# Four tiles rather than two in each step of a sparse expert stage, with the stage's rows kept in an older buffer

## The chip, the cores and the metric

The kernel runs on one core of a Trainium2 chip. The metric is the device time of one execution in microseconds (us). Three runs of the kernel before took 706.16, 703.55 and 699.71 us; the median is 703.55. The core has five engines with instruction streams of their own, which meet only by semaphores: TensorE (PE), VectorE (DVE), ScalarE (ACT), GpSimd (POOL) and SyncE (SP, which issues DMAs).

## The reference

One decoder layer over 32 sequences of 128 rows of 128 numbers: a gated recurrence, an attention over a context of 77 rows, and a sparse feed-forward layer, each with a residual and a layer norm. Only the last layer is touched here. In the reference each of its 16 experts is computed for every row and weighted by a gate that is zero for all but the row's four best experts:

```python
logits = hidden_states @ router_w + router_b
probs = jax.nn.softmax(logits, axis=-1)
topw, topi = jax.lax.top_k(probs, K)            # K = 4 of E = 16
topw = topw / jnp.sum(topw, axis=-1, keepdims=True)
combine = jnp.sum(jax.nn.one_hot(topi, E) * topw[..., None], axis=2)
...
    hmid = jax.nn.gelu(x @ w1e + b1e, approximate=False)     # 128 -> 256
    return (acc + (hmid @ w2e + b2e) * ce[:, None], None)    # 256 -> 128
...
x = _layernorm(x + _L0_ffn_ref(x, ...), axis=-1)
```

## The kernel before, in words

The kernel computes only the four experts that a row needs. It has three stages, one behind the other on most engines.

**The first two thirds** (to about 414 us) do recurrence, attention and routing, batch by batch. In it ACT writes exponentials into `Ex` (two buffers of 77 partitions x 3 x 512 numbers, line 97), which PE reads for the attention. At its end POOL scatters each row four times, with its gate weight, into `xs` in the chip's memory, sorted by expert (L619). The rows of one expert fill whole tiles of 128 rows; at most 143 tiles (`NT`) in all. Tables on DVE (`tile_row`, `tile_col`) tell for each tile where in `xs` it begins and which expert's weights it wants. The tables of the first 48 tiles (`EARLY_TILES`) are made early, those of the other 96 at the start of the next stage (`last_counts`, `tiles_left`, `late_tables`).

**The expert stage** goes over the tiles in steps of `PAIR` = 2; there are `NP` = 72 steps, in rounds of `XR` = 12. Step m works like this, each part on its engine, in the order in which the engine's program is written:

- SP, `load` (L386 loads the registers, L391 issues): one DMA per tile, 128 rows of `xs` into one of 12 slots of `xin`. From the second round on it waits until the scatters of the step 12 earlier are done with the slot.
- PE, `turn_in` (L991): turns the rows of each tile by a transpose into a bank (`psX`). This runs `LEAD_X` = 4 steps ahead.
- ACT, `turned` (L1337): copies the turned rows from the bank to `xinT`, one instruction per step.
- PE, `hidden` (L1002): the first layer, `xinT` against the weights in `wcur`, into a bank `psH`; `LEAD_W` = 2 steps ahead. Two matmuls a tile; each appears in the trace as two.
- ACT, `hidden` (L1346): gelu with bias into `hid`, two instructions a tile; behind them (L1351) the second bias times the gate weight, one a tile.
- PE, `outputs` (L1012): the second layer, into a bank `psY3`.
- DVE, `results_out` (L1909): `yout` = result times gate weight plus bias, one instruction a tile.
- DVE, `expert_weights` (L1897 loads registers with the tiles' experts, L1899 copies): copies each tile's weights (642 numbers a partition) from `wall`, where all experts lie, into a slot of `wcur`. There are `WR` = 4 slots, so this is for step m + 4, and it waits until the result of step m is written.
- POOL, `results_to_rows` (L646): one indirect DMA per tile, which scatters the 128 result rows into `ys`.

So PE's program in a steady step m reads: turn step m + 4, first layer of m + 2, second layer of m. DVE's reads: result rows of m, weights for m + 4. The buffers between engines are two deep (`psX`, `xinT`, `psH`, `hid`, `psY3`), four deep (`wcur`, `yout`) and twelve deep (`xin`), counted in steps.

At the start of the stage SP issues the loads of round 0, then waits for `pads_known` (the count of rows per expert) and writes padding rows (L291), then issues the loads of the other early round, then waits for the late tables. DVE first makes four steps of weight copies, then the counts and late tables, then the first result. PE makes the count by one matmul (L1026) behind the first two turns.

**The last stage** (from about 669 us) reads `ys` back, adds up four rows each and normalizes.

## Time and profile before

| what | value |
|---|---|
| profiled execution, device time | 706.16 us |
| its span in the trace | 704.4 us |
| median of three runs | 703.55 us |
| busy share of the span: PE, DVE, ACT, POOL | 76%, 63%, 59%, 56% |
| mean granted clock of TensorE | 0.869 of full speed |
| expert stage, by first weight copies and last scatter | about 414.6 to 668.6 us |

The profile is of one execution, which took 706.16 us; its trace spans 704.4, and 1.8 lie around it. Busy time is summed over the whole span, though only the expert stage is changed; so the rows below are mostly taken from stretches of that stage. A releaser ("<-") is what ended the idle time before an instruction. Ends of matmuls are modelled in the trace.

### The profile page before, as it was taken

The numbers are of one execution on the slowest core, as the hardware profiler recorded it, in microseconds if no ns is written. First come the engines' busy times: TensorE is split into PE (matmuls) and PEld (weight loads), VectorE is DVE, ScalarE is ACT, GpSimd is POOL, SyncE is SP. The second block draws the span as 40 slices with busy tenths as digits, with TensorE's granted clock in tenths as the row PEclk, the third lists the DMA queues.
The fourth block names the chain that finished last, engine by engine and source line by source line (L and its number), as shares of the span: only waits on it lengthen the run. The fifth ranks groups of instructions, "written<-read, shape, count | busy, mean of one in ns | idle before, by whom it ended". The sixth has DMA issues, their size and how long they took to land.

```text
span 704.4 us, 16483 instructions
## 1 busy us (share of the span) xinstructions
PE 537.9 (76%) x4188; PEld 428.0 (61%) x4188; DVE 441.6 (63%) x1601; ACT 417.6 (59%) x1223; POOL 392.1 (56%) x492
## 2 busy tenths in 40 slices
PE   5878888799888788778978456666677778777696
PEld 2565666566666566555755346655667777677464
DVE  6799997678767666666675676544444444435246
ACT  5688995477556555555564334656556666546427
POOL 6768543012556555555565667656565566667622
PEclk9899999798969987988696558999998888899899
DMA  6000101122222222222128445332222222221097
GB/s 195 23 25 17 40 2 28 30 48 58 75 71 74 73 69 66 74 68 65 54 64 226 127 120 146 107 87 76 76 75 78 74 73 78 78 69 51 16 331 267
DMA packets 86502, 59.42 MB, mean 84 GB/s; under 512 B 39052, under 2 KB 76946, under 8 KB 86192
## 3 DMA queue, kind: packets, MB, share of 16 engines
q1 hardware_dynamic: 76624, 41.33, 21.5%
q0 software_dynamic: 8672, 16.93, 7.2%
q10 hardware_dynamic: 1152, 0.53, 0.3%
q8 instruction: 22, 0.36, 0.2%
q14 instruction: 32, 0.26, 0.1%
HBM read 32.32 MB, written 23.22 MB: 79 GB/s over the span
## 4 chain that ended last, share of the span: by engine, by line
PE 32%; issue 16%; DVE 13%; another core or an unknown queue 4%; DMA 4%; DVEq 2%; ACT 2%; POOL 2%; SPq 1%; POOLq 1%; ACTq 0%
PE bank L1002 8%; PE bank L1012 7%; PE bank L786 4%; DMA yin<-ys 3%; PE bank L803 3%; DVE mx L1643 2%; DVE wcur L1899 2%; DVEq L1897 2%; PE bank L812 2%; DVE yout L1909 2%; PE bank L915 1%; POOL bd L597 1%; PE bank L824 1%; PE bank L991 1%
## 5 line engine op out<-in xcount | busy, mean ns | idle before, releaser
L646 POOL DMA_INDIRECT ys<-yout,xin x143 | 148.9, 1041 | 88.4 <-issue 45.2
L619 POOL DMA_INDIRECT xs<-xrow,slots x128 | 128.2, 1001 | 78.2 <-DVE mx L1643 36.3
L1002 PE MATMUL bank<-xinT,wcur 128*128 128x128 f32 x572 | 92.4, 312 | 54.3 <-DVE wcur L1899 36.9
L1002 PEld LDWEIGHTS bank<-xinT,wcur 128*128 128x128 f32 x572 | 80.9, 218 | 66.3 <-ACT xinT L1337 33.9
L1346 ACT ACTIVATE hid<-bank,wcur 128x128 f32<-128x128 f32 x286 | 82.2, 378 | 53.2 <-PE bank L1012 35.1
L1899 DVE COPY wcur<-wall 128x642 f32 x143 | 68.1, 518 | 56.0 <-DVE yout L1909 38.4
L1643 DVE TENSOR_REDUCE mx<-bank 128x4 f16<-128x308 f32 x128 | 61.1, 477 | 51.2 <-PE bank L786 32.4
L1909 DVE SCALAR_TENSOR_TENSOR yout<-bank,xin,wcur 128x128 f32<-128x128 f32 x143 | 43.3, 344 | 74.0 <-PE bank L1012 49.2
L1012 PE MATMUL bank<-wcur,hid 128*128 128x128 f32 x572 | 83.7, 295 | 1.3 <-ACT hid L1346 1.3
L1233 ACT ACTIVATE Ex<-bank 77x512 f32<-77x512 f32 x128 | 74.3, 587 | 14.9 <-PE bank L803 9.5
L1012 PEld LDWEIGHTS bank<-wcur,hid 128*128 128x128 f32 x572 | 78.3, 212 | 1.7 <-ACT hid L1346 1.6
L786 PE MATMUL bank<-bd,qs 97*128 97x308 f16 x128 | 43.2, 337 | 34.3 <-POOL bd L597 18.7
L597 POOL TENSOR_TENSOR bd<-src,bmask 101x308 f16<-101x308 f16 x32 | 22.3, 697 | 80.2 <-DVE w L1650 51.7
L803 PE MATMUL bank<-qs,bd 101*77 101x128 f16 x512 | 57.5, 247 | 1.8 <-ACT qs L1227 1.8
L786 PEld LDWEIGHTS bank<-bd,qs 97*128 97x128 f16 x128 | 14.9, 117 | 70.2 <-issue 48.6
L1337 ACT ACTIVATE xinT<-bank 128x256 f32<-128x256 f32 x72 | 28.1, 391 | 48.4 <-PE bank L1002 30.4
L803 PEld LDWEIGHTS bank<-qs,bd 101*77 101x77 f16 x512 | 49.6, 136 | 5.8 <-ACT qs L1227 2.4
L1351 ACT ACTIVATE wcur<-wcur,xin 128x128 f32<-128x128 f32 x143 | 51.2, 426 | 0.0
L812 PE MATMUL bank<-Ex,w 77*32 77x512 f32 x256 | 45.5, 716 | 0.7 <-issue 0.2
L991 PE MATMUL bank<-ident,xin 128*128 128x128 f32 x143 | 30.1, 294 | 11.8 <-ACT xinT L1337 10.2
L824 PE MATMUL bank<-ident,outT 128*128 128x128 f32 x128 | 26.3, 343 | 3.8 <-issue 3.8
L1239 ACT ACTIVATE outT<-bank 128x512 f32<-128x512 f32 x32 | 19.1, 598 | 15.4 <-PE bank L812 8.4
(243 smaller groups left out, 1210.7 us busy)
## 6 DMA issues: line engine op xcount, KB each, us to landing
xin<-xs SPq DMA_DIRECT2D x143, 65.0 KB
yin<-ys SPq DMA_DIRECT2D x16, 512.0 KB
qs<-qtrip SPq DMA_DIRECT2D x96, 32.0 KB
ys<-yout,xin POOLq DMA_INDIRECT x143
xTg<-xT_dram SPq DMA_DIRECT2D x8, 256.0 KB, 2.9
X<-x_dram SPq DMA_DIRECT2D x1, 2048.0 KB, 9.0
x1s<-X SPq DMA_DIRECT2D x32, 64.0 KB
qtrip<-qhl SPq DMA_DIRECT2D x32, 64.0 KB
```

The source lines that it names most:

```text
L619: pool.indirect_dma_start(words, bass.IndirectOffsetOnAxis(ap=slots[p][:, r:r + 1], axis=0), xrow[p][:, r, 0:RW], None).then_inc(s(f"scatt ...
L646: pool.indirect_dma_start(ys, bass.IndirectOffsetOnAxis(ap=xin[d][:, j, E:E + 1].bitcast(U32), axis=0), yout[d % WR][:, j, :], None, bound ...
L786: pe.matmul(psL1[:, 0:QD * C], qs[p][0:MASK + 1, j, :], bd[p][0:MASK + 1, :, :].rearrange("p h c -> p (h c)"), start=True, stop=True).then ...
L803: mm = pe.matmul(psL2[j % 2][0:C, h * T:(h + 1) * T], bd[p][0:TOPS, h, :], qs[p][0:TOPS, j, :], start=True, stop=True)
L812: mm = pe.matmul(psV[32 * j:32 * j + 32, :], w9[p][:, :], Ex[p % 2][:, j, :], start=True, stop=True)
L1002: mm = pe.matmul(psH[d % 2][:, (j * NI + c) * P:(j * NI + c + 1) * P], wcur[d % WR][:, j, c * P:(c + 1) * P], xinT[d % 2][:, j * P:(j + 1) ...
L1012: mm = pe.matmul(psY3[d % 2][:, j * E:(j + 1) * E], hid[d % 2][:, j, c, :], wcur[d % WR][:, j, I + c * E:I + (c + 1) * E], start=(c == 0), ...
L1233: act.activation(Ex[p % 2][:, j, :], psL2[j % 2][0:C, :], ACT.Exp).then_inc(s("E_ready"), 1)
L1346: ins = act.activation(hid[d % 2][:, j, c, :], psH[d % 2][:, (j * NI + c) * P:(j * NI + c + 1) * P], ACT.Gelu, bias=wcur[d % WR][:, j, 2 * ...
L1643: dve.tensor_reduce(mx16[p % 2][:, j, 1:1 + QD], psL1[:, 0:QD * C].rearrange("p (h c) -> p h c", c=C), AX.X, ALU.max).then_inc(s("mx_ready ...
L1899: ins = dve.tensor_copy(wcur[d % WR][:, j, :], wrow[:, bass.ds(dve.snap(col[j], min_val=0, max_val=(NE - 1) * WROW), WROW)])
L1909: ins = dve.scalar_tensor_tensor(yout[d % WR][:, j, :], psY3[d % 2][:, j * E:(j + 1) * E], xin[d][:, j, E + 1:RW], wcur[d % WR][:, j, 2 * ...
```

## The change

A step takes four tiles rather than two (`PAIR` = 4): 36 steps, in three rounds of 12 instead of six. The leads stay at four and two steps, the buffers at two, four and twelve steps; so each holds twice the tiles. The 48 early tiles are one round now, not two.

What a step needs in banks grows: the first layer's results of four tiles take two banks (`psH`, four banks in all), so `psY3` moves up to banks 6 and 7, and the counts (`psC`) lie in bank 7, which the second layer of step 1 writes too. So that layer first waits for `pads_known`, which DVE signals when it has read the counts.

The first-layer rows of the expert stage get no buffers of their own. `Ex` becomes 128 partitions high; `xinT` is its third row of 512, `hid` its first two. In the program listings and the trace of the changed kernel both therefore read `Ex`.

```diff
@@ -94,7 +94,8 @@
...
         mx16 = [sb(f"mx16{p}", [P, NQ, 1 + QD], F16) for p in range(2)]
-        Ex = [sb(f"Ex{p}", [C, NQ, QD * T]) for p in range(2)]
+        Ex_all = [sb(f"Ex{p}", [P, NQ, QD * T]) for p in range(2)]
+        Ex = [t[0:C, :, :] for t in Ex_all]
         rden = sb("rden", [P, NH])
@@ -116,7 +117,7 @@
...
         NT = N_TOK * TOP // P + NE - 1
-        PAIR = 2
+        PAIR = 4
         NP = (NT + PAIR - 1) // PAIR
@@ -209,8 +210,9 @@
...
         xin = [expert_part(f"xin{p}", [P, PAIR, RW]) for p in range(XR)]
-        xinT = [expert_part(f"xinT{p}", [P, PAIR * P]) for p in range(2)]
-        hid = [expert_part(f"hid{p}", [P, PAIR, NI, P]) for p in range(2)]
+        assert NQ >= 3 and QD * T == PAIR * P and 2 * QD * T == PAIR * NI * P
+        xinT = [t[:, 2, :] for t in Ex_all]
+        hid = [t[:, 0:2, :].rearrange("p a (j c r) -> p (a j) c r", c=NI, r=P) for t in Ex_all]
         yout = [expert_part(f"yout{p}", [P, PAIR, E]) for p in range(WR)]
@@ -978,7 +980,7 @@
...
-            psX, psH, psY3, psC = banks[0:2], banks[2:4], banks[4:6], banks[6]
+            psX, psH, psY3, psC = banks[0:2], banks[2:6], banks[6:8], banks[7]
             pe.wait_ge(s("E_ready"), NQ * B)
@@ -999,12 +1001,14 @@
...
                     for c in range(NI):
-                        mm = pe.matmul(psH[d % 2][:, (j * NI + c) * P:(j * NI + c + 1) * P], wcur[d % WR][:, j, c * P:(c + 1) * P], xinT[d % 2][:, j * P:(j + 1) * P], start=True, stop=True)
+                        mm = pe.matmul(psH[2 * (d % 2) + j // 2][:, (j % 2 * NI + c) * P:(j % 2 * NI + c + 1) * P], wcur[d % WR][:, j, c * P:(c + 1) * P], xinT[d % 2][:, j * P:(j + 1) * P], start=True, stop=True)
                 mm.then_inc(s("hid_ps"), 1)
...
                 pe.wait_ge(s("hid_ready"), m + 1)
+                if isinstance(m, int) and m == 1:
+                    pe.wait_ge(s("pads_known"), 1)
                 if not (isinstance(m, int) and m < 2):
@@ -1323,7 +1327,7 @@
...
-            psX, psH = banks[0:2], banks[2:4]
+            psX, psH = banks[0:2], banks[2:6]
             act.wait_ge(s("gates0"), 1)
@@ -1343,7 +1347,7 @@
...
                     for c in range(NI):
-                        ins = act.activation(hid[d % 2][:, j, c, :], psH[d % 2][:, (j * NI + c) * P:(j * NI + c + 1) * P], ACT.Gelu,
+                        ins = act.activation(hid[d % 2][:, j, c, :], psH[2 * (d % 2) + j // 2][:, (j % 2 * NI + c) * P:(j % 2 * NI + c + 1) * P], ACT.Gelu,
                                              bias=wcur[d % WR][:, j, 2 * I + c:2 * I + c + 1])
@@ -1850,7 +1854,7 @@
...
-            psC = banks[6]
+            psC = banks[7]
@@ -1885,7 +1889,7 @@
...
-            psY3 = banks[4:6]
+            psY3 = banks[6:8]
             wrow = wall[:, :, :].rearrange("p e w -> p (e w)")
```

The number of instructions per tile stays, except for register loads, the copies of turned rows and the waits, which come once a step. The order of the parts stays as well; each is twice as long. On DVE a steady step of before, result rows and weight copies for the step four later (ISA rows set an address from a register):

```order
L1909 SCALAR_TENSOR_TENSOR yout<-bank,xin,wcur 128x128 x2
L1897 TENSOR_LOAD tile_col
L1899 ISA
L1899 COPY wcur<-wall 128x642
L1899 ISA
L1899 COPY wcur<-wall 128x642
```

The same place of the changed kernel:

```order
L1913 SCALAR_TENSOR_TENSOR yout<-bank,xin,wcur 128x128 x4
L1901 TENSOR_LOAD tile_col
L1903 ISA
L1903 COPY wcur<-wall 128x642
L1903 ISA
L1903 COPY wcur<-wall 128x642
L1903 ISA
L1903 COPY wcur<-wall 128x642
L1903 ISA
L1903 COPY wcur<-wall 128x642
```

One register load now stands between four result rows and four copies. On PE the start of the stage in the kernel before: turns of steps 0 and 1, the counts (L1026), and on to the second layers of steps 0 and 1 (L1012):

```order
L991 MATMUL bank<-ident,xin 128x128 x4
L1026 MATMUL bank<-before,ones 128x16
L1002 MATMUL bank<-xinT,wcur 128x128 x4
L991 MATMUL bank<-ident,xin 128x128 x2
L1002 MATMUL bank<-xinT,wcur 128x128 x4
L1012 MATMUL bank<-wcur,hid 128x128 x4
L991 MATMUL bank<-ident,xin 128x128 x4
L1002 MATMUL bank<-xinT,wcur 128x128 x4
L991 MATMUL bank<-ident,xin 128x128 x2
L1002 MATMUL bank<-xinT,wcur 128x128 x4
L1012 MATMUL bank<-wcur,hid 128x128 x4
```

And of the changed kernel:

```order
L993 MATMUL bank<-ident,xin 128x128 x8
L1030 MATMUL bank<-before,ones 128x16
L1004 MATMUL bank<-Ex,wcur 128x128 x8
L993 MATMUL bank<-ident,xin 128x128 x4
L1004 MATMUL bank<-Ex,wcur 128x128 x8
L1016 MATMUL bank<-wcur,Ex 128x128 x8
L993 MATMUL bank<-ident,xin 128x128 x8
L1004 MATMUL bank<-Ex,wcur 128x128 x8
L993 MATMUL bank<-ident,xin 128x128 x4
L1004 MATMUL bank<-Ex,wcur 128x128 x8
L1016 MATMUL bank<-wcur,Ex 128x128 x8
```

The counts now stand behind eight turned tiles instead of four, and the second layer of step 1, the last row of each piece, behind the turns of 24 tiles instead of 12.

## Rows read from the trace of the kernel before

**Rows 1.** Busy time by stretch: start:end, length, engines (instructions), clock, DMA share, GB/s.

```profile
414.60:453.20 38.60, 26.30 (x171) 23.47 (x171) 25.14 (x54) 20.43 (x69) 27.36 (x25) 0.83 0.47 124
453.20:638.00 184.80, 135.61 (x980) 125.19 (x981) 83.65 (x222) 109.99 (x384) 113.14 (x110) 0.91 0.28 76
638.00:668.60 30.60, 21.89 (x144) 19.32 (x144) 11.69 (x32) 16.01 (x52) 21.76 (x21) 0.89 0.10 31
```

**Rows 2.** Groups by line, 453.2 to 668.6: count, busy, mean ns, idle before.

```profile
L646 POOL DMA_INDIRECT ys<-yout,xin x131 | 135.6, 1035 | 81.6 <-issue 40.9 <-DVE yout L1909 40.6
...
L1899 DVE COPY wcur<-wall 128x642 f32 x122 | 58.3, 518 | 50.0 <-DVE yout L1909 36.1 <-issue 13.8
L1909 DVE SCALAR_TENSOR_TENSOR yout<-bank,xin,wcur 128x128 f32<-128x128 f32 x129 | 39.1, 343 | 67.1 <-PE bank L1012 45.9 <-remote 15.1 <-issue 6.0
```

**Rows 3.** Waits, 453 to 638: engine, line, waited for: total us, times, longest.

```profile
POOL ys L646 <- DVE yout L1909: 37.6, 23, 2.7
DVE yout L1909 <- PE bank L1012: 36.7, 20, 3.0
...
DVE wcur L1899 <- DVE yout L1909: 33.9, 41, 1.0
PE bank L1002 <- DVE wcur L1899: 31.0, 15, 3.3
ACT hid L1346 <- PE bank L1012: 28.1, 22, 3.2
```

**Rows 4.** Chain of work that ended last, 570 to 582: start, us, what.

```profile
571.35 1.13 PE bank L1002 x8
572.48 0.89 PE bank L1012 x8
573.37 0.22 PE bank L991 x2
...
578.19 2.01 PE bank L1002 x8
580.20 1.64 PE bank L1012 x8
```

**Rows 5.** Timeline of DVE in the same stretch: start, us, what, [idle before].

```profile
575.76 0.61 DVE L1909 SCALAR_TENSOR_TENSOR yout<-bank,xin,wcur 128x128 f32<-128x128 f32 x2 [2.22 <-PE bank L1012]
577.19 0.90 DVE L1899 COPY wcur<-wall 128x642 f32 x2 [0.82 <-DVE yout L1909]
```

**Rows 6.** Two stretches side by side, columns of rows 1: the granted clock.

```profile
564.58:567.99 3.41, 2.99 (x14) 3.02 (x15) 1.74 (x5) 1.97 (x7) 2.50 (x4) 0.50 0.25 73
567.99:578.23 10.24, 7.20 (x61) 6.58 (x60) 4.93 (x13) 6.51 (x24) 5.82 (x6) 1.00 0.30 82
```

**Rows 7.** Timeline of POOL, its scatters near the end of the stage.

```profile
657.30 0.98 POOL L646 DMA_INDIRECT ys<-yout,xin  x1 [0.30 <-issue]
...
667.61 0.98 POOL L646 DMA_INDIRECT ys<-yout,xin  x1 [0.30 <-issue]
```

**Rows 8.** Groups by line on the page, whole span: ACT.

```profile
L1346 ACT ACTIVATE hid<-bank,wcur 128x128 f32<-128x128 f32 x286 | 82.2, 378 | 53.2 <-PE bank L1012 35.1
...
L1351 ACT ACTIVATE wcur<-wcur,xin 128x128 f32<-128x128 f32 x143 | 51.2, 426 | 0.0
...
L1239 ACT ACTIVATE outT<-bank 128x512 f32<-128x512 f32 x32 | 19.1, 598 | 15.4 <-PE bank L812 8.4
```

**Rows 9.** Timeline of DVE at the start of the stage.

```profile
416.13 2.58 DVE L1899 COPY wcur<-wall 128x642 f32 x6 [0.35 <-issue]
...
430.56 0.61 DVE L1909 SCALAR_TENSOR_TENSOR yout<-bank,xin,wcur 128x128 f32<-128x128 f32 x2 [0.24 <-issue]
...
434.38 0.61 DVE L1909 SCALAR_TENSOR_TENSOR yout<-bank,xin,wcur 128x128 f32<-128x128 f32 x2 [1.62 <-remote]
```

**Rows 10.** Timeline of SP's queue at the start: first loads and pads.

```profile
411.45 24.95 SPq L391 DMA_DIRECT2D xin<-xs  x24
436.93 6.10 SPq L291 DMA_DIRECT2D xs<-pad  x8
```

## The prediction

> **What bounds the kernel now.** I read the busy time by stage first. The expert stage runs from about 414.6 to 668.6 us; its two steady stretches, 453.2 to 638 and 638 to 668.6, carry 110 and 21 scatters of result tiles on POOL, one scatter per tile [rows 1]. That is 184.80 / 110 = 1.68 us a tile, then 30.60 / 21 = 1.46, together 215.4 / 131 = 1.644. Only this stage changes, so the question is what sets 1.64 us a tile.
>
> Then the grouped lines of the same stretch. A scatter takes 1.035 us on POOL [rows 2], and with work waiting the next starts 0.30 later [rows 7]: 1.335 a tile, the lowest pace POOL allows. So POOL is not the bound for some 0.3 us of every tile. PE, in the chain of work at full clock, needs for a pair of tiles 1.13 for the first layer (L1002), 0.89 for the second (L1012) and 0.22 for turning the rows of a coming pair (L991): 2.24, or 1.12 a tile [rows 4]. DVE per tile has 58.3 / 122 = 0.48 of weight copies and 39.1 / 129 = 0.30 of result rows [rows 2], and 0.82 per step between the two, where it waits for its own result and loads the registers that address the copies [rows 5]: 2 x 0.78 + 0.82 = 2.38 a pair. No engine fills 3.29 us a pair.
>
> The waits say why. POOL waits for result rows 23 times (37.6 us); DVE waits 20 times for the second layer (36.7); and PE's first layer waits 15 times for weight copies (31.0) [rows 3]. These are one ring: second layer of step d, result rows of d, weight copies for d+4, first layer of d+4. From the end of a second layer PE has T, H, O, T (turn, first layer, second layer, turn) before it needs those copies: 0.22 + 1.13 + 0.89 + 0.22 = 2.46 a pair. The hand-off on DVE takes 0.61 + 0.82 + 0.96 = 2.39, and 0.1 to start PE: no slack. So whenever a result is told late, all of PE stops. In the chain a second layer ends at 573.37 by the profile, but DVE starts on it only at 575.76, 2.4 late; the copies for the step in question end at 578.09, and PE starts again at 578.19 [rows 4, 5], after 2.30 idle. Then it is slow: the first layer takes 2.01 instead of 1.13, the second 1.64 instead of 0.89. The granted clock shows this: 0.50 in a stretch of 3.41 us and 1.00 in the 10.24 behind it [rows 6]; that is 1.2 and 2.4 GHz. So a cycle of 13.65 us loses about 2.3 to the stop and 3.41 / 2 = 1.7 to the clock. Four pairs need 8.96, and 8.96 + 4.0 = 12.96 is close to the 13.2 that they take. I don't know why results are told late; in the profile's rows PE's ends are modelled.
>
> **The change, term by term.** *Work per tile:* the same matmuls, gelus, scatters and loads; none saved. *DVE's fixed part:* 0.82 per four tiles, not per two: the step is 4 x 0.78 + 0.82 = 3.94 [rows 2, 5]. *The slack:* T, H, O, T doubles to 4.92, the hand-off becomes 3.94 + 0.1 = 4.04, so a result may come 0.9 late at no cost. *ACT:* the turned copy becomes one 128x512 piece. The trace has an ACT copy of that shape out of a bank, 0.598; with 82.2 / 286 = 0.287 of busy time per gelu and 51.2 / 143 = 0.358 per scaled bias row [rows 8], eight and four of them, a step is 0.60 + 2.30 + 1.43 = 4.33. *POOL:* 4 x 1.335 = 5.34. So PE 4.48, DVE 3.94, ACT 4.33 all lie under POOL's 5.34.
>
> *The stall that is left.* A release 2.4 late cost a stop of 2.3; with 0.9 of slack it costs about 1.5. I keep the clock's 1.7 whole, since I can't say that a shorter stop avoids it. If such a release comes once per 13.65 us, PE works 13.65 - 1.5 - 1.7 = 10.45, or 9.3 tiles: 1.46 a tile. If it comes once per eight tiles: (8.96 + 3.2) / 8 = 1.52. I take 1.50 while rows are still loaded. In the last 12 steps nothing is loaded any more (a load runs 12 steps ahead), and there the pace before was 1.46 rather than 1.68 [rows 1]. These are 47 tiles now instead of 23; they should run at POOL's 1.335.
>
> *Start.* Sixteen weight copies stand ahead of the tables and the first result instead of eight: 8 x 0.43 = 3.4 us, the first result rows at about 434 instead of 430.56, but four tiles at once, where the second pair came at 434.38 before [rows 9]. The first loads go out at 24.95 / 24 = 1.04 a tile [rows 10], below every pace above. SP now sends 48 before it pads rows, not 24; the eight pads (6.10) and the next loads come about 25 us later. Step 12's rows are wanted when step 8 runs, at about 453 + 20 x 1.5 = 483; the loads begin at about 470. Cover 13 us; if it were gone, PE would stop once for what is missing. The new wait for `pads_known` ahead of the second layer of step 1 (a bank is shared with the counts) holds PE until about 423 (the copies end at 418.71 now, and 3.4 later then); ahead of that layer stand turns of 24 tiles, whose loads go out until 411.45 + 24 x 1.04 = 436: nothing. I put the start at 0, with 2 us either way.
>
> *Moved storage:* the first layer's rows in the store of exponentials, the same instructions from another address; and PE reads the store for the last time, in its own order, ahead of the first turn of the stage. Nothing, since the trace has no price by address.
>
> *End:* the last result is followed by three scatters instead of one; that is inside a count at POOL's pace.
>
> **Sum.** 84 tiles x 1.50 + 47 x 1.335 = 126.0 + 62.7 = 188.7 instead of 215.4: -26.7. The profiled execution took 706.16 (span 704.4), so 679.5; the median of the three runs, 703.55, is 2.6 lower: 676.9, I say 677. Bounds of the pace: POOL's 131 x 1.335 = 174.9, -40.5, 663; and no gain, 703.5, with 2 us for the start 705.5. For the unknown lateness between these I am nearer to the lower end, because DVE's 0.82 and the slack are arithmetic.
>
> **Rivals.** (1) *POOL paces all of it*: the slack takes in every late release, the clock stays up, 1.335 a tile: 663. For it: all other engines have at least 0.86 us of room a step. Against: 2.4 is more than 0.9.
>
> (2) *The lateness belongs to the work, and nothing is won*: a result is told late by twice as much where a step has twice the matmuls, and the clock falls as often per tile. Then 1.64 stays: 703 to 705. For it: DVE's wait of 2.4 is behind PE's modelled end [rows 4, 5], and nothing in the trace shows PE's true end. The Trainium skill (Perfetto Trace Analysis, "Per-instruction lifecycle: what the profiler-reported window actually captures") says the same, that TensorE's reported end is estimated from the instruction rather than observed; if the missing time is real work, this rival holds, and the trace can't refute it. Against: stretches without loads ran at 1.46 with the same matmuls [rows 1].
>
> (3) *Slower, by the clock*: a step is twice as long, so when PE does stop, what follows at 1.2 GHz is a first and a second layer of four tiles, 2 x (2.01 + 1.64 + 0.22) = 7.74 a step [rows 4], 1.94 a tile, well over POOL's pace. With a share s of steps slow, (1 - s) x 5.34 + s x 7.74 = 6.58 (today's four tiles) gives s = 0.52: from about half the steps on, the change loses. At three quarters the step is 7.14, 131 x 1.785 = 233.8, +18.4: 722. For it: each slow stretch in the trace begins behind a stop of PE [rows 4, 6], and POOL's pace alone would leave PE 0.86 us idle per step, in one piece. Against: today the slow stretch is 3.41 of 13.65, a quarter, with more idle time per tile than forecast. The Trainium skill speaks against this change too: TensorE: Matmul & The Clock Gate, "HAM oscillation — how this bites in real kernels", tells of bursts of matmuls with long waits between them, whose clock falls in every wait, so that each burst starts slow. By that rule each step would start slow and rival 3 would hold; the trace of before agrees in the one stop quoted.
>
> **How the numbers follow.** My forecast has 0.50, with a range of its own of 667 to 692; rival 1 has 0.22, rival 2 0.17, rival 3 0.11. One per cent, about what a measurement of this kernel can tell from no change, is 696.5 and 710.6. Faster: forecast and rival 1, 0.72. Same: nearly all of rival 2, 0.16. Slower: rival 3 and a little of rival 2, 0.12. The range 660 to 705 leaves out rival 3, the edge of rival 2 and something below POOL's pace (scatters 0.05 shorter), about 0.19.
>
> **What would show it.** Right: scatters back to back, 0.30 apart, through the last 47 tiles; DVE with some 3.9 us of work per step; waits of the first layer for weight copies well under 31 us; the stage over at about 642. Rival 1: scatters 0.30 apart from 460 on. Rival 2: result rows as late or later behind PE's modelled ends, per tile. Rival 3: a granted clock below 0.8 in the stage, first layers of four tiles at 4 us. The start is wrong if the thirteenth step waits for its loads. My number is wrong above all if the frequency of late releases changes with the number of matmuls in a step.

## The result, and the profile after

The changed kernel takes 695.69 us in the median (690.44 to 701.68), the kernel before, run beside it on the same chip, 702.04 (699.70 to 706.16). The ratio is 0.9904, with a 95% interval of 0.9871 to 0.9937: 6.4 us less, not the 26.7 of the sum. Repeated later it was 0.9945 (0.9895 to 0.9996; 695.67 against 700.50). The profiled execution took 698.84 us, 7.3 less than the 706.16 of before. The ratios in this text are those on record for the fast runs of both kernels, so they are not quotients of the medians.

(One correction to the description ahead: the store of exponentials holds four rows of 512 columns per buffer, not three. Nothing in the sum hangs on it.)

The busy time by stretch, columns as in [rows 1]; the second and third row are the 84 and the 47 tiles of the sum:

```profile
409.20:450.00 40.80, 33.95 (x228) 31.46 (x229) 28.89 (x66) 25.18 (x81) 28.09 (x26) 0.80 0.55 140
450.00:588.00 138.00, 106.26 (x759) 97.96 (x758) 61.26 (x170) 80.83 (x274) 86.87 (x84) 0.89 0.31 83
588.00:661.00 73.00, 52.10 (x319) 44.60 (x317) 24.07 (x70) 33.17 (x112) 46.56 (x47) 0.84 0.12 37
```

138.00 / 84 = 1.643 us a tile, where 1.50 was forecast, and 73.00 / 47 = 1.553, where 1.335 was. Together 211.0 for the 131 tiles: before they took 215.4 [rows 1], the sum had 188.7. So of the 7.3 us between the two profiled executions 4.4 are here. The rest: the expert stage begins 5.4 earlier (409.2 against 414.6), its start costs 2.2 more (40.8 against 38.6), and the end 0.3 (36.1 from the last row's stretch to the end of the span, against 35.8). The earlier beginning is no term of the sum, for the change alters no instruction ahead of this stage, and it comes and goes: the first weight copy starts at 404.9 to 411.6 in the fifteen traces with a step of four (mean 408.2) and at 407.4 to 415.3 in the five with a step of two (mean 413.0). The means differ by 4.8, the ranges overlap; what makes it so, no run here tells, and it may be a good part of the 6.4. How much of the gain lies in the stage itself is not settled either: from the first weight copy to the last scatter it takes 251.9 us here and 252.4 in a repeat, and 253.7 and 260.1 in the kernel before.

The page's groups that answer to [rows 2] and [rows 8] (busy us, mean ns, idle before and what ended most of it):

```profile
L648 POOL DMA_INDIRECT ys<-yout,xin x143 | 147.0, 1028 | 86.9 <-issue 45.4
L1350 ACT ACTIVATE Ex<-bank,wcur 128x128 f32<-128x128 f32 x286 | 78.4, 406 | 59.0 <-remote 42.6
L1913 DVE SCALAR_TENSOR_TENSOR yout<-bank,xin,wcur 128x128 f32<-128x128 f32 x143 | 40.1, 342 | 109.5 <-remote 87.8
L1903 DVE COPY wcur<-wall 128x642 f32 x143 | 63.4, 506 | 17.4 <-DVE yout L1913 8.7
```

Every piece of work costs about what it did (a gelu's mean is 406 ns instead of 378 [rows 8], though their busy time in all is 78.4 instead of 82.2). What is new is who is waited for. The waits from 450 to 640 (total us, times, longest), beside [rows 3]:

```profile
DVE yout L1913 <- remote: 71.8, 13, 6.7
...
ACT Ex L1350 <- remote: 35.7, 9, 5.2
POOL ys L648 <- DVE yout L1913: 31.9, 12, 3.8
ACT Ex L1341 <- remote: 29.1, 8, 6.0
...
PE bank L1004 <- DVE wcur L1903: 10.0, 5, 2.8
```

PE waits for weight copies 10.0 us instead of 31.0: there the slack works. But DVE, and ACT with it, now wait up to 6.7 us for "remote". That is the view's word for a releaser which it finds in no engine's rows at that time. DVE and ACT wait here for PE's semaphores, so it means that PE's signal came long after the modelled end of the matmul that sends it. The three timelines of one such event show it. PE (start, us, what, idle before):

```profile
480.78 1.95 PE L1016 MATMUL bank<-wcur,Ex 128*128 128x128 f32 x16
482.57 0.60 PE L993 MATMUL bank<-ident,xin 128*128 128x128 f32 x4
483.00 1.95 PE L1004 MATMUL bank<-Ex,wcur 128*128 128x128 f32 x16
484.79 0.94 PE L1016 MATMUL bank<-wcur,Ex 128*128 128x128 f32 x7
486.11 0.48 PE L1016 MATMUL bank<-wcur,Ex 128*128 128x128 f32 x2 [0.37 <-issue]
487.53 0.48 PE L1016 MATMUL bank<-wcur,Ex 128*128 128x128 f32 x2 [0.94 <-issue]
488.25 0.27 PE L1016 MATMUL bank<-wcur,Ex 128*128 128x128 f32 x1 [0.24 <-issue]
488.98 0.69 PE L1016 MATMUL bank<-wcur,Ex 128*128 128x128 f32 x4 [0.47 <-issue]
```

DVE and ACT, which take PE's results (result rows; gelu):

```profile
487.58 1.13 DVE L1913 SCALAR_TENSOR_TENSOR yout<-bank,xin,wcur 128x128 f32<-128x128 f32 x4 [5.35 <-remote]
...
490.86 1.11 DVE L1913 SCALAR_TENSOR_TENSOR yout<-bank,xin,wcur 128x128 f32<-128x128 f32 x4
...
501.06 1.13 DVE L1913 SCALAR_TENSOR_TENSOR yout<-bank,xin,wcur 128x128 f32<-128x128 f32 x4 [6.71 <-remote]
```

```profile
487.64 2.18 ACT L1350 ACTIVATE Ex<-bank,wcur 128x128 f32<-128x128 f32 x8 [4.46 <-remote]
...
501.12 2.18 ACT L1350 ACTIVATE Ex<-bank,wcur 128x128 f32<-128x128 f32 x8 [5.16 <-remote]
```

POOL's scatters at the same time:

```profile
477.44 1.09 POOL L648 DMA_INDIRECT ys<-yout,xin  x1 [3.01 <-DVE yout L1913]
...
486.85 0.99 POOL L648 DMA_INDIRECT ys<-yout,xin  x1 [0.30 <-issue]
489.56 1.09 POOL L648 DMA_INDIRECT ys<-yout,xin  x1 [1.72 <-issue]
...
498.97 0.99 POOL L648 DMA_INDIRECT ys<-yout,xin  x1 [0.30 <-issue]
503.04 1.09 POOL L648 DMA_INDIRECT ys<-yout,xin  x1 [3.08 <-DVE yout L1913]
```

The second layer that begins at 480.78 ends at 482.73 by the model. PE's semaphore event for it stands at 487.55, and DVE (its result rows) and ACT (whose gelu writes over the rows that this layer read) start on it at 487.58 and 487.64, 4.85 and 4.91 after the modelled end. PE's rows go on for 27 more matmuls without a gap, then trickle, two and one at a time, with nothing that they wait for. It all comes loose when POOL's run of eight scatters, mostly 1.29 us from start to start, is at its end (the last one lasts from 486.85 to 487.84). The next run ends at 499.96, and at 501.06 and 501.12 DVE and ACT start again, within 0.06 us of each other; DVE had been idle for 6.71 us. The layer that they waited for ended at 496.27 by the model (494.32 and 1.95), 4.8 earlier. Then two steps' results are out, eight more scatters follow, and POOL has been dry for 3.08. Eight scatters and such a dry spell make 503.04 - 489.56 = 13.48 us, 1.69 a tile. Four pairs took 13.2 before. The rhythm is the same, and this is where the expected gain went.

The trace of before has the same sign on a smaller scale. The result that [rows 5] shows coming at 575.76 came when a run of four scatters had just ended (573.97 and 0.98 make 574.95), and POOL was then dry for 2.36:

```profile
573.97 0.98 POOL L646 DMA_INDIRECT ys<-yout,xin  x1 [0.30 <-issue]
577.31 1.22 POOL L646 DMA_INDIRECT ys<-yout,xin  x1 [2.36 <-DVE yout L1909]
```

### The profile page after: what moved, and what is told of

Its sections match the earlier page's. It is cut to its first block, busy times and chain, and to the rows that moved or that the text cites. A ratio compares the mean times of both kernels' runs of the same rounds, so it can differ in the third digit from the quotient of the medians.

```text
span 697.1 us, 15825 instructions
## 1 busy us (share of the span) xinstructions
PE 536.2 (77%) x4188; PEld 427.7 (61%) x4188; DVE 434.9 (62%) x1600; ACT 409.6 (59%) x1187; POOL 391.2 (56%) x492
## 4 chain that ended last, share of the span: by engine, by line
PE 29%; DVE 14%; issue 11%; another core or an unknown queue 11%; DMA 4%; POOL 3%; ACT 3%; DVEq 2%; SPq 1%; POOLq 1%; ACTq 0%
PE bank L1004 7%; PE bank L1016 6%; PE bank L788 4%; DMA yin<-ys 3%; PE bank L805 3%; DVE wcur L1903 3%; DVE yout L1913 2%; DVE mx L1647 2%; PE bank L917 2%; PE bank L993 2%; POOL bd L599 2%; PE bank L826 1%; DMA xs<-xrow,slots 1%; POOL ys L648 1%
## 5 line engine op out<-in xcount | busy, mean ns | idle before, releaser
L1350 ACT ACTIVATE Ex<-bank,wcur 128x128 f32<-128x128 f32 x286 | 78.4, 406 | 59.0 <-remote 42.6
L1004 PE MATMUL bank<-Ex,wcur 128*128 128x128 f32 x572 | 89.9, 313 | 21.6 <-issue 11.2
L1016 PE MATMUL bank<-wcur,Ex 128*128 128x128 f32 x572 | 84.3, 296 | 22.3 <-issue 16.9
L1004 PEld LDWEIGHTS bank<-Ex,wcur 128*128 128x128 f32 x572 | 81.9, 224 | 29.9 <-issue 29.6
L1016 PEld LDWEIGHTS bank<-wcur,Ex 128*128 128x128 f32 x572 | 76.9, 211 | 26.2 <-issue 20.1
L1903 DVE COPY wcur<-wall 128x642 f32 x143 | 63.4, 506 | 17.4 <-DVE yout L1913 8.7
L1355 ACT ACTIVATE wcur<-wcur,xin 128x128 f32<-128x128 f32 x143 | 47.9, 469 | 0.0
L1341 ACT ACTIVATE Ex<-bank 128x512 f32<-128x512 f32 (+1 forms) x36 | 22.2, 618 | 41.7 <-remote 34.8
L993 PE MATMUL bank<-ident,xin 128*128 128x128 f32 x143 | 25.6, 294 | 13.1 <-issue 9.0
L1652 DVE TENSOR_SCALAR src<-bank,thr,mult 5x77 f16<-5x77 f32 x32 | 11.9, 372 | 26.5 <-remote 15.9
```

What stands on the lines that cost most here:

```text
L1004: mm = pe.matmul(psH[2 * (d % 2) + j // 2][:, (j % 2 * NI + c) * P:(j % 2 * NI + c + 1) * P], wcur[d % WR][:, j, c * P:(c + 1) * P], xinT[ ...
L1016: mm = pe.matmul(psY3[d % 2][:, j * E:(j + 1) * E], hid[d % 2][:, j, c, :], wcur[d % WR][:, j, I + c * E:I + (c + 1) * E], start=(c == 0), ...
L1350: ins = act.activation(hid[d % 2][:, j, c, :], psH[2 * (d % 2) + j // 2][:, (j % 2 * NI + c) * P:(j % 2 * NI + c + 1) * P], ACT.Gelu, bias ...
L1355: ins = act.activation(b2, b2, ACT.Copy, scale=xin[d % XR][:, j, E + 1:RW])
L1903: ins = dve.tensor_copy(wcur[d % WR][:, j, :], wrow[:, bass.ds(dve.snap(col[j], min_val=0, max_val=(NE - 1) * WROW), WROW)])
```

## The experiments

The theory after this reading: **while POOL issues scatters without a break, PE's results are held back**, and come when the run ends. The rivals: the lateness is PE's own work, told in proportion to the matmuls (rival 2); it is the traffic, of loads or of result rows, rather than POOL's issuing; it is the clock. Runs without a ratio beside them are one execution each.

**Half the scatters**, with the step of four and with the step of two. The last stage reads an input of the same size in place of the rows that are now missing.

```diff
-                for j in range(tiles_of(m)):
+                for j in range(0, tiles_of(m), 2):
                     pool.indirect_dma_start(ys, ...)
```

> The changed kernel with every second scatter of result rows left out on POOL (tiles 0 and 2 of a step are scattered, 1 and 3 are not; the last stage reads the input in place of the rows it would get back). PE, ACT, DVE and the loads do all their work. Theory A (PE's results are told late because POOL scatters without a pause): POOL is now busy 2.6 us of a step, late results of 4 to 6 us vanish or fall below 1.5 us, and the pace goes from 1.69 us a tile to what PE, ACT and DVE need, 1.15 to 1.3; the stage from the first result rows to the last scatter takes 165 to 190 us instead of 233. Theory B (the lateness belongs to PE's own work or clock): results stay 4 to 6 us late and the stage takes 220 to 235. Theory C (the loads do it): no change while loads run, 1.6 to 1.7 a tile over the first 96 tiles.

> The same cut made in the kernel before: of each pair of tiles only the first is scattered. Theory A: the late results vanish here too, and the pace goes from 1.64 to about 1.25 us a tile (hand-off on DVE 2.49 a pair, PE 2.24 to 2.46), the stage about 175 to 190 us instead of 238; then the step of four tiles has its hand-off hidden and is the faster of the two by up to 0.1 a tile. Theories B and C: about 1.6 a tile, stage 225 to 240.

Measured: 609.34 us with the step of four, 634.61 with that of two. Busy time by stretch of the first and of the second, with the same matmuls per tile as ever:

```profile
450.00:550.00 100.00, 99.75 (x883) 98.54 (x883) 70.02 (x200) 92.78 (x322) 51.45 (x50) 1.00 0.37 94
```

```profile
450.00:550.00 100.00, 94.51 (x760) 85.64 (x760) 63.18 (x170) 84.24 (x297) 44.78 (x42) 1.00 0.33 86
```

PE is busy throughout, at a granted clock of 1.00, and needs 1.02 to 1.05 us a tile (result rows over tiles 12 to 96). In the same stretch of the change itself it starts 552 matmuls instead of 883. Each of PE's semaphore events can be set beside the last modelled end of its line ahead of it. By that, 42 of 100 came over 2.5 us late in the changed kernel, and 2 of 85 here, both of them ahead of the first scatter of result rows, while POOL still scatters rows into `xs`. In the kernel before it is 17 of the 189 behind 430 us, at most 5.5 us late, where the changed kernel has up to 9.6: the lateness grew with the step. All this refutes rival 2's reason: the same matmuls are told in time when POOL issues less. And it separates the two steps: with the lateness gone, the step of two is held by the hand-off on DVE, in this timeline:

```profile
503.38 0.97 DVE L1899 COPY wcur<-wall 128x642 f32 x2 [0.81 <-DVE yout L1909]
504.27 0.59 DVE L1909 SCALAR_TENSOR_TENSOR yout<-bank,xin,wcur 128x128 f32<-128x128 f32 x2
505.68 0.96 DVE L1899 COPY wcur<-wall 128x642 f32 x2 [0.82 <-DVE yout L1909]
```

A step every 2.3 to 2.4 us, the 2.39 of the prediction: 1.2 a tile against 1.02. The times differ by 25.3 us, but 5.2 of that lie ahead of the stage, where the change does nothing (first weight copies at 408.88 and 414.07); the stage takes 163.0 against 182.8, so 19.8 belong to the step. That is three quarters of the gain that was forecast, and in the complete kernel the late results cover it.

**All result rows written by ACT's queue**, as plain stores to consecutive places (so the output rows stand in another order); POOL issues none.

```diff
-                    pool.indirect_dma_start(ys, ...)
+                    act.dma_start(ys[bass.ds(k * P, P), :], yout[d % WR][:, j, :])
```

> The changed kernel with POOL idle in the expert stage: the result rows of each tile are stored in one piece (not scattered to their places) by a DMA that ACT issues two steps later; the same bytes go to the same memory. Theory A in the form that POOL's issuing does it: no late results, pace 1.15 to 1.4 us a tile, set by ACT, which has 4.33 us a step and four DMA issues more. In the form that the stores' traffic does it: late results of 2 us and more stay. Theory B: 1.6 a tile as before.

Measured: 603.82 us, 1.0 a tile. Its stretch:

```profile
450.00:550.00 100.00, 100.00 (x900) 100.00 (x899) 71.35 (x203) 95.22 (x325) 0.00 (x0) 1.00 0.51 130
```

None of 105 PE results is late by over 1.65 us, and behind 430 us none by more than 0.01. So with POOL silent the modelled ends agree with the events, and what stands between the two in the other runs is a delay that the model doesn't see. More bytes move in this stretch than in the changed kernel (130 GB/s against 85), the DMA engines are busier (0.51 against 0.31), and nothing is late: it is not the amount of traffic. Whether it is POOL's issuing or that the rows go to scattered places, this run doesn't separate, for it changes both.

**One load for four tiles** from the second round on (the other three tiles keep the rows of the first; the last stage reads an input).

```diff
-                    for j in range(tiles_of(m)):
+                    for j in range(tiles_of(m) if isinstance(i, int) and i < 1 else 1):
                         sp.dma_start(xin...)
```

> The changed kernel with three of four loads of rows left out from step 12 on (PE, ACT and DVE then work on rows that lie there from earlier; the last stage reads the input in place of the rows it would get back). Theory C (loads delay the results): the pace over the middle tiles falls below 1.4. Theory A: the loads matter little; the middle tiles go at 1.57 to 1.69, as the last 47 tiles of the changed kernel do, which have no loads any more, and the stage takes 222 to 232.

Measured: 697.50 us. 1.55 to 1.70 a tile, 42 of 93 results late. Not the loads either, though the DMA engines' share fell to 0.17.

**Half-precision matmuls**, whose work for PE is much smaller; more copies and the same scatters.

```diff
+        w16 = [expert_part(f"w16{p}", [P, PAIR, 2 * I], F16) for p in range(WR)]
-        xinT = [t[:, 2, :] for t in Ex_all]
+        xinT = [t[:, 2, 0:PAIR * P // 2].bitcast(F16) for t in Ex_all]
...
```

> The changed kernel with both layers' operands in 16 bits: DVE's weight copies, ACT's copy of turned rows and gelu write 16-bit numbers; the sums stay in 32. A matmul then appears once in the trace instead of twice, 5 per tile instead of 9, and PE's work per tile falls from 1.02 to about 0.5 us. If PE's results are held back in proportion to the matmuls that finish while POOL scatters, late results fall to about half (2 to 3 us) and POOL paces the stage more often: 1.4 to 1.5 a tile, 200 to 215 us. If a result is held until POOL pauses, however few matmuls there are, the rhythm of eight scatters and a pause stays: 1.6 to 1.7 a tile, 230 us. Theory B (PE's own work): the lateness goes with the work, 1.335 a tile.

Measured: 688.98 us (the kernel before on this chip: 704.52). PE is busy for 44.6 of 100 us, at a granted clock of 0.54, and still the stage runs at 1.46, 1.55 and 1.31 a tile (tiles 12 to 48, to 96, to 142), POOL being dry 16 times (idle for over 1 us), and DVE waits for "remote" for up to 8.1 us. About half of PE's busy time per tile (44.6 us beside 65 scatters, against 78.6 beside 61) buys 4 to 11% of the pace: PE's work isn't what sets it.

**The clock** shows in the trace of the change itself. Two stretches of the changed kernel at full clock, which is 2.4 GHz:

```profile
459.90:490.60 30.70, 24.32 (x192) 21.92 (x191) 14.18 (x40) 18.25 (x64) 19.41 (x19) 1.00 0.35 95
545.20:582.80 37.60, 27.53 (x221) 25.24 (x219) 17.21 (x48) 22.46 (x78) 23.80 (x23) 1.00 0.28 77
```

30.70 / 19 = 1.62 and 37.60 / 23 = 1.63 a tile, hardly under the 1.643 with the slow stretches in it.

**Pauses on POOL.** If unbroken issuing holds PE back, a pause should let the results out. First one per step: POOL waits until its own last scatter has landed.

```diff
+                pool.wait_ge(s(f"y_out{d % WR}"), 16 * PAIR * (XR // WR * i + d // WR + 1))
```

> The changed kernel, complete, but POOL waits after each step's four scatters until they have landed before it takes the next step: at least 1.1 us of pause every four tiles, where it now pauses about 3 us every eight. Theory A: PE's results come once per step, in each pause, late by at most about 5 us, and the pace is about 5.2 + 1.2 to 1.6 = 6.4 to 6.8 us a step, 1.6 to 1.7 a tile: no slower than now although POOL waits more often. Theory B: POOL's wait adds to its work where it ran without one, the pace gets worse, 1.75 to 1.95 a tile, and the moments at which PE's results are told have no relation to POOL's pauses.

Measured: 735.22 us, slower, but in the way that the theory wants: 5 of 90 results are late, and POOL is the bound. The pace is another matter: it lies in the 1.75 to 1.95 of theory B, because a landing holds POOL for some 2.3 to 2.5 us where at least 1.1 was expected. Its timeline:

```profile
503.03 0.98 POOL L648 DMA_INDIRECT ys<-yout,xin  x1 [0.31 <-issue]
506.48 0.98 POOL L648 DMA_INDIRECT ys<-yout,xin  x1 [2.46 <-DMA ys<-yout,xin]
...
513.94 0.98 POOL L648 DMA_INDIRECT ys<-yout,xin  x1 [2.27 <-DMA ys<-yout,xin]
```

A step costs 513.94 - 506.48 = 7.46 us, 1.87 a tile. The cure costs more than the illness. So I tried shorter pauses: a small fill of a scratch tile on POOL, behind each scatter or behind every second.

```diff
...
+                    pool.memset(idle[:, :], 0.0)      # 128x4
```

> The changed kernel, complete, with a small fill of 128x4 numbers on POOL after every scatter of result rows, so that scatters stand about 1.6 us apart instead of 1.29. Theory A1 (it is the unbroken run of scatters that holds PE's results back, and any pause lets them through): late results fall below 1.5 us and POOL runs evenly, about 1.6 to 1.65 a tile, the stage as long as now (230 to 237) or a little longer although each tile costs POOL 0.35 more. Theory A2 (a pause must be long, or POOL's work itself is what counts, not its spacing): late results of 4 to 6 us stay and the stage gets longer by up to 143 x 0.35 = 50 us.

> As the run with a pause after every scatter, but after every second one: about 1.47 us a tile on POOL. Theory A1: late results fall, the stage takes 210 to 220 us instead of 233, and this kernel is faster than the changed one by 13 to 23 us. Theory A2: late results stay, the stage takes 235 to 258.

Measured: 702.66 and 699.30 us, nothing changed, because no pause was made:

```profile
503.55 1.08 POOL L649 DMA_INDIRECT ys<-yout,xin  x1 [3.01 <-DVE yout L1920]
504.63 0.33 POOL L656 MEMSET idle<- 128x4 f32 x1
504.94 0.99 POOL L649 DMA_INDIRECT ys<-yout,xin  x1
```

The fill lies in the 0.30 us that POOL leaves between two scatters anyway; they still start 1.39 apart here, as behind any dry spell, and 1.29 later in the run. These two runs say nothing on the theory. (Around each fill stand a semaphore and a wait for the fill before it, left out here.)

Larger fills, then: two of 128x512 behind every eighth scatter and behind every fourth (the edit shown), and one of 128x256 behind each.

```diff
+                    if j % 4 == 3:
+                        for r in range(2): pool.memset(outT[:, 0:512], 0.0)
...
```

> The changed kernel, complete, with two fills of 128x512 numbers on POOL (0.5 to 0.6 us each) behind the scatters of every second step: a pause from scattering of about 1.4 us every eight tiles, taken while result rows of a further step are waiting. Theory A3 (PE's results are told when POOL has stopped scattering for about 1 us, and today POOL stops only when it has nothing left): POOL then no longer runs dry for 3.1 us per eight tiles, and the cycle falls from 13.5 to about 10.4 + 1.4 = 11.8 us, 1.48 a tile; the stage 210 to 220 us instead of 233, the run 13 to 23 us faster than the changed kernel. Theory A4 (a fill on POOL holds results back as a scatter does, or the pause must be longer): 1.7 a tile or worse, the run 5 to 20 us slower than the changed kernel.

> The same two fills behind every step's four scatters: a pause of 1.4 us every four tiles. Theory A3: results are told once per step, POOL is never without work, (5.2 + 1.4) / 4 = 1.65 a tile, evenly; the stage about as long as the changed kernel's 233. Theory A4: eight scatters and a dry spell of 3 us as now, with 2.8 of fills in between: 1.9 to 2.0 a tile.

> A fill of 128x256 numbers (about 0.35 us) behind every scatter. The fills of 128x4 tried before fitted into the 0.30 us that stand between scatters anyway, which stayed 1.29 apart; this one spaces them 1.45 to 1.6 apart. If spacing alone lets results through: no late ones over 1.5 us, 1.5 to 1.6 a tile, the stage 215 to 230. If not: the rhythm of eight and a dry spell stays, 1.85 to 1.95 a tile.

Measured: 700.93 us (ratio 0.9861, 0.9823 to 0.9899), 709.07 and 695.17, with 709.05 for the kernel before on this chip. A rest per eight leaves 45 of 95 results late, and POOL dry for longer than the rest:

```profile
507.51 0.98 POOL L648 DMA_INDIRECT ys<-yout,xin  x1 [0.30 <-issue]
508.47 0.56 POOL L656 MEMSET outT<- 128x512 f32 x1
509.19 0.53 POOL L656 MEMSET outT<- 128x512 f32 x1 [0.15 <-POOL outT L656]
511.76 1.07 POOL L648 DMA_INDIRECT ys<-yout,xin  x1 [2.05 <-DVE yout L1920]
```

So theory A3's pace of 1.48 doesn't come (it is 1.83, 1.71 and 1.42 over tiles 12 to 48, to 96 and to 142), and A4's loss of 5 to 20 us doesn't either. A rest per four makes the results punctual (5 of 92 late) but costs POOL as much as it saves. Spreading it, a little behind each scatter, is best: POOL is dry only once, though 14 of 83 results are late even so, by up to 8.6 us. The next runs time that, with both steps, and with a fill half as long:

```diff
...
+                    pool.memset(outT[:, 0:256], 0.0)      # or 0:128
```

> The changed kernel with a fill of 128x256 numbers on POOL behind every scatter, as looked at once; now timed. If the spacing does it: 1.45 to 1.55 us a tile, the stage 222 to 228 us from the first result rows to the last scatter, and the run 0.970 to 0.985 of the kernel before, faster than the changed kernel's 0.990. If the one look was luck: 0.99 to 1.0.

> The same fill in the kernel before, steps of two tiles. If late results come from unbroken scatters whatever the step: they shrink here too, POOL paces both kernels at about 1.5 us a tile, and this one runs at 0.975 to 0.99 of the kernel before, the longer step adding nothing or up to 5 us. If the spacing works only with the slack of the longer step (a result 1 to 2 us late still stops PE in steps of two): 0.99 to 1.02.

> Half the fill: 128x128 numbers, 0.21 us, scatters about 1.36 apart instead of 1.5. If the spacing has to reach a certain length: late results as in the changed kernel, 1.65 a tile, ratio 0.99 to 1.0. If less spacing costs less and still lets results through: 1.40 to 1.45 a tile, the stage 205 to 215, ratio 0.955 to 0.975.

Measured against one kernel before at 706.66 us: step of four with 128x256: 689.86, ratio 0.9775 (0.9704 to 0.9845); step of two with 128x256: 694.79, 0.9809 (0.9726 to 0.9892); step of four with 128x128: 704.43, 0.9955 (0.9913 to 0.9997). POOL with 128x256, then with 128x128:

```profile
500.93 1.03 POOL L648 DMA_INDIRECT ys<-yout,xin  x1 [0.17 <-POOL outT L654]
501.95 0.34 POOL L654 MEMSET outT<- 128x256 f32 x1
502.45 0.98 POOL L648 DMA_INDIRECT ys<-yout,xin  x1 [0.17 <-POOL outT L654]
503.42 0.34 POOL L654 MEMSET outT<- 128x256 f32 x1
503.93 0.98 POOL L648 DMA_INDIRECT ys<-yout,xin  x1 [0.17 <-POOL outT L654]
```

```profile
507.92 0.98 POOL L648 DMA_INDIRECT ys<-yout,xin  x1 [0.17 <-issue]
508.89 0.24 POOL L654 MEMSET outT<- 128x128 f32 x1
511.99 0.99 POOL L648 DMA_INDIRECT ys<-yout,xin  x1 [2.87 <-DVE yout L1918]
```

Scatters mostly 1.48 apart (503.93 - 502.45; about one in four 1.7 to 1.8, where the fill meets a weight copy on DVE): 4 of 75 results late, POOL hardly ever dry. Scatters mostly 1.37 apart: 39 of 90 late, and the dry spells are back. So 0.11 us more per scatter on the engine that sets the pace makes the kernel faster. It works as well on the kernel before, and the two steps then can't be told apart (0.9775 and 0.9809, with wide intervals): in both POOL with its fill is the bound, and the hand-off's 1.2 lies below it. The step of four with the 128x256 fill beats both kernels.

**The storage alone**: the whole change, moved rows and new wait with it, but two tiles a step.

```diff
-        PAIR = 4
+        PAIR = 2
...
```

> The kernel before, steps of two tiles, with the rest of the change: the first layer's rows in the store of exponentials, the banks moved, the wait for the counts. The first stage ended 5 us earlier in every profile of a kernel with steps of four than in the two with steps of two (last scores reduced at 376 to 380 against 382). If the moved store or the banks do that, this kernel gains 4 to 7 us over the one before, without a longer step; if it comes with the longer step (code and buffers of the expert stage), this one takes as long as before, within 2 us.

Measured: 711.13 us against 709.05, ratio 0.9995 (0.9958 to 1.0032). With steps of two the storage and the wait cost nothing that shows in an interval of about 0.4% either way, so what the change does comes, as far as this shows, from the step. The first weight copy stands at 415.33 here, so the moved storage gives no sign of being what lets the stage begin earlier.

**Repeats, and the fill with half precision.**

> The kernel before once more. If the first stage's earlier end belongs to the kernels with steps of four: its last scores are reduced at 381 to 384 us and the first weight copies begin at 413 to 416, as in the three profiles with steps of two so far. If it varies from run to run by as much: anywhere from 405 to 416. The expert stage: 250 to 260 us from the first weight copies to the last scatter.

> The changed kernel once more. Expected: POOL in runs of eight or twelve scatters with dry spells of 2 to 4 us between them; 1.6 to 1.7 us a tile while rows are loaded and 1.45 to 1.6 in the last 47; from the first weight copies to the last scatter 250 to 256 us; the first weight copies anywhere from 405 to 415.

> The changed kernel with 16-bit operands in both layers (5 matmuls a tile in the trace instead of 9) and the small fill of 128x128 numbers behind every scatter, which spaces scatters about 1.4 us and gave little in 32 bits. If the results that PE finishes while POOL scatters need time in proportion to the matmuls: now the small fill is enough, 1.40 to 1.45 a tile, ratio 0.95 to 0.965. If the spacing alone counts: dry spells as with the small fill in 32 bits, 1.55 to 1.65 a tile, ratio 0.975 to 0.985, no better than 16 bits without a fill (0.978 in one look).

The repeated kernel before took 704.87 us and began the stage at 407.39, outside the 413 to 416 of the first expectation: the beginning varies from run to run. From the first weight copy to the last scatter the stage takes 251.9 and 252.4 us after, and 253.7 and 260.1 before: shorter after in both, by 2 and by 8 us. Half precision with the fill of 128x128 takes 689.96 us (0.9858, 0.9827 to 0.9889); without a fill its one run took 688.98 (0.978 of its kernel before), so this fill brings nothing visible in the time there either. In the trace it does something, for POOL is dry 5 times instead of 16; neither expectation came as written.

## Why the prediction was right or wrong

**The step that failed is "the stall that is left".** It took a result that is 2.4 us late as a given, set 0.9 of slack against it and kept 1.5. The lateness wasn't a given. It lasts as long as POOL's run of scatters does, and so with twice the tiles per step it became 4.85 and more, where 0.9 is of no use. With half the scatters the lateness is gone and the same matmuls run at 1.02 to 1.05 a tile. The prediction did say that it didn't know why results are late; the sum should then have carried "grows with the step" as an equal case. This step priced the 84 tiles at 1.50; they took 1.643.

**The last 47 tiles at 1.335** failed for the same reason. They run up to 12 scatters at a time and then stop, 1.553 a tile. That nothing is loaded any more does little, as the run with few loads shows. The quicker pace of the last stretch before, 1.46 [rows 1], was read as a matter of loads; no run here says what it was.

**The engines' needs were near.** PE was put at 1.12 a tile, and 1.00 to 1.02 appears when nothing holds it; DVE's hand-off of 2.39 a pair appears with half the scatters; its step of four, put at 3.94, takes 3.28 where it runs freely (487.58 to 490.86); POOL's 1.335 is 1.29 in a run, 1.39 behind a dry spell. **The slack was right too**: PE waits for weight copies 10.0 us instead of 31.0, and with half the scatters the step of four wins 19.8 us in the stage over the step of two. It was worked out for a ring of PE and DVE, and the ring that decides has POOL in it: no rows, no scatters; no end of the scatters, no results.

**The start** came out at +2.2 (forecast 0, 2 either way); the first result rows stand 18.4 us behind the first weight copy (409.17 to 427.59), where it was 15.7 before (414.9 to the 430.56 of [rows 9]); the second step follows at once. Part of the +2.2 is already a late result: DVE waits 6.85 us for the third step's, until 441.22. SP was through with its 48 loads and its pads at about 447. PE's first two turns wait for rows, for 1.91 and 2.20 us up to 409.70 and 412.99 (before, the first waited 1.26); that costs nothing, as DVE comes to the first result rows only behind its tables, after 0.24 us of idle time. No later turn waits for a load, the thirteenth step's included. **Moved storage and the new wait** are worth nothing that can be seen, as the storage run shows for steps of two.

**Rival 2** gave 703 to 705 on 0.17 and said what came: late by twice as much for a step twice as long. Its outcome was nearer than the forecast's 677 (695.69 is 7.3 us from 703 and 18.7 from 677); its reason was wrong: the missing time isn't matmul work, since the same matmuls need 1.02 a tile when fewer scatters stand beside them. The rule of the Trainium skill that it leaned on (Perfetto Trace Analysis, "Per-instruction lifecycle: what the profiler-reported window actually captures"), that TensorE's end is an estimate, holds in this trace, with 4.85 us between the modelled end and the first row that depends on it. What the runs don't bear out is the step from there to slow matmuls: with POOL silent the events come within 0.01 us of the modelled ends.

**Rival 1** (POOL paces all) was out of reach for the same reason as the forecast. **Rival 3** (slower, by the clock) did not come: the mean granted clock is 0.869, as before. In the stage's three stretches it fell a little, from 0.83, 0.91 and 0.89 [rows 1] to 0.80, 0.89 and 0.84. The Trainium skill (TensorE: Matmul & The Clock Gate, "HAM oscillation — how this bites in real kernels") tells of bursts of matmuls between long waits, each of which starts slow. Here stretches of 30.7 and 37.6 us, in which PE was idle for up to 1.83 and 2.21 us at a time, ran at a granted 1.00, and the pace was the same.

The time lies within the range of 660 to 705 and outside the forecast's own 667 to 692. By the bound of 1% the ratio is "the same" by a hair, which had 0.16: too little, for a mechanism that was known not to be understood. (In microseconds 695.69 lies under the bound of 696.5, which was worked out from a kernel before of 703.55; beside the change it took 702.04.)

**What stays open** is first what POOL and PE share. The runs show that scatters mostly 1.29 to 1.37 apart hold PE's results, and that those 1.48 apart do so seldom (4 of 75 in one profile, 14 of 83 in another of the same fill) and half as many not at all; not through what, POOL's issuing or the scattered writes. Then why the stages ahead end earlier on average with a step of four. Nor is it settled whether the matmuls themselves stand still or only their signals: PE's rows run on for 27 matmuls and then stall, which fits a queue that fills, but the ends are modelled.

## What to carry to other kernels

When a wait ends long after the modelled end of what it waits for, look at what every other engine does in that time before pricing the lateness as a constant; an unbroken run on an engine that has no part in the wait is a suspect. Halving that engine's work is a cheap way to know. And an engine at its own full pace is not always the kernel's best pace: here some 0.2 us more from scatter to scatter (1.48 for 1.29) was worth 1 to 2%, no less than doubling the step; but look in the timeline whether the rest really moves the next start.

## What the runs showed of the hardware

- Indirect scatters that POOL issues back to back, 1.29 us apart, hold back PE's results for up to 9.6 us (42 of 100 by over 2.5 us). At 1.48 apart 4 of 75 are late, and 14 of 83 in a second profile; with plain stores from ACT's queue, none of 105.
- A fill of 128x4 on POOL between two scatters didn't move the next start (1.29 as without it). One of 128x256 took 0.34 us alone and 0.58 while DVE copied weights, and four weight copies then took up to 2.40 us instead of 1.72 to 1.87.

```profile
504.96 2.40 DVE L1908 COPY wcur<-wall 128x642 f32 x4 [0.51 <-DVE yout L1918]
```

- With POOL silent PE's semaphore events came within 0.01 us of the modelled ends of its matmuls, behind 430 us.
- The half-precision kernel ran at a granted clock of 0.54 from 450 to 550 us, PE busy for 44.6 of these 100, and was quicker than the changed kernel all the same.
